# A four-layer gated cross-attention kernel: order of Gate's copy, loads, key row and constant products

### Which function is being tuned?

```python
def _L0_xattn_ref(q, k, v, Wq, bq, Wk, bk, Wv, bv, mask):
    query = q @ Wq + bq
    key_p = k @ Wk + bk
    value = v @ Wv + bv
    scores = jnp.einsum('btd,bsd->bts', query, key_p) / jnp.sqrt(dim_k)
    scores = jnp.where(mask[:, None, :] == 0, -jnp.inf, scores)
    weights = jax.nn.softmax(scores, axis=-1)
    return jnp.einsum('bts,bsd->btd', weights, value)
...
# layers 0 and 3: one head, then a mixture of 8 experts; layers 1 and 2: 16 heads, then a spectral and a ternary block
x = x + jnp.tanh(g_xattn[0]) * _L0_xattn_ref(_layernorm(x), ctx_1024, ctx_1024, ...)
x = x + jnp.tanh(g_ffn[0]) * _L0_ffn_ref(_layernorm(x), ...)
...
x = x + jnp.tanh(g_xattn[3]) * _L3_xattn_ref(ctx_1024, ctx_1024, _layernorm(x), ...)
x = x + jnp.tanh(g_ffn[3]) * _L3_ffn_ref(_layernorm(x), ...)
```

### What does the change do?

Seven things change. In each step of `one_gate` ScalarE copies Gate's turned rows before it computes the exponentials. The load of most of x is issued once the context has landed, and the context is issued behind two small loads. The weights of layer 0's key row are computed first, into a bank of their own, and VectorE copies them before it normalizes the first rows. VectorE normalizes the second batch before it takes the maxima of the first in layer 0. Layer 3's key row is split into three bf16 parts by GpSimd, which DMAs lay on three partitions of browT, and one bf16 product over three rows adds it to the scores. Fewer constant products are issued: 8 for 15, 2 for 4, none for 12 at the start; 6 for 8 and 15 for 18 in steps of layer 3 (`FILL`), 9 for 12 and 5 for 22 behind it.

```diff
-FILL = {0: {0: 6}, 3: {5: 8, 6: 14, 7: 18}}
+FILL = {0: {0: 6}, 3: {5: 6, 6: 14, 7: 15}}
...
+        c.at = 15360
+        kpart = c.take(NB * SK, dt=BF16)
...
             sp.dma_start(W["v0"][:, :, :], d["Wv0"]).then_inc(load["values"], 16)
+            sp.wait_ge(load["ctx"], 16)
             sp.dma_start(x[:, 4:, :], d["x"][:, 4:, :]).then_inc(load["x"], 16)
...
+            for p in range(3):
+                sp.wait_ge(su["parts"], p + 2)
+                sp.dma_start(browT[p:p + 1, 0, :], kpart[0:1, :]).then_inc(load["parts"], 16)
...
+                def key_part(p):
+
+                    if p == 0:
+                        g.wait_ge(su["krow"], 2)
+                        g.wait_ge(multi["s_ps"], 2 * NB)
+                    else:
+                        g.wait_ge(load["parts"], 16 * (p + 1))
+                    g.tensor_copy(kpart[0:1, :], krow[0:1, :])
+                    g.drain().then_inc(su["parts"], 1)
+                    if p < 2:
+                        g.tensor_tensor(krow[0:1, :], krow[0:1, :], kpart[0:1, :], ALU.subtract)
+                        g.drain()
...
+                    if NB <= s < NB + 3:
+                        key_part(s - NB)
+                    elif s == NB + 3:
+                        g.wait_ge(load["parts"], 16 * 4)
...
-            fill(psum[7], 15)
+            fill(psum[7], 8)
...
-            fill(psum[7], 4)
+            fill(psum[7], 2)
             pe.wait_ge(su["wT_sb"], 2)
             pe.wait_ge(load["cols"], 16)
+            column(psum[7][:, 0:KC], WT[:, 1], COL["q0"]).then_inc(su["col_ps"], 1)
             product(psum[4], WT[:, 1], WT[:, 0]).then_inc(su["B_ps"], 1)
             column(psum[5][:, 0:KC], WT[:, 0], COL["k0"])
-            column(psum[5][:, KC:2 * KC], WT[:, 1], COL["q0"])
...
-                    else:
-                        pe.wait_ge(su["krow"], 1 + L // 3)
+                    elif L == 0:
+                        pe.wait_ge(su["krow"], 1)
+                    else:
+                        pe.wait_ge(load["parts"], 16 * 4)
                     o = psum[3][:, 0:TB * SK].rearrange("p (t n) -> p t n", t=TB)
-                    mm(o, onesf[0:1, :], bcast(krow[0:1, k * SK:(k + 1) * SK], 1, TB), True, False)
+                    if L == 0:
+                        mm(o, onesf[0:1, :], bcast(krow[0:1, k * SK:(k + 1) * SK], 1, TB), True, False)
+                    else:
+                        mm(o, ones[0:3, :], bcast(browT[0:3, 0, k * SK:(k + 1) * SK], 1, TB), True, False)
...
                     if n == 3:
-                        fill(psum[3], 12)
+                        fill(psum[3], 9)
...
                     if L == 0:
-                        fill(psum[7], 12)
                         pe.wait_ge(load["values"], 32)
                         keys_values(0)
...
                         fill(psum[3], 40)
                         pe.wait_ge(gt["moved"], 16 * NT)
-                        fill(psum[3], 22)
+                        fill(psum[3], 5)
...
-            act.dma_start(ctxT[:, :, :], d["ctxT"]).then_inc(load["ctx"], 16)
             act.dma_start(tg[:, :], d["g"].partition_broadcast(P)).then_inc(load["tiny"], 16)
             act.dma_start(m0_i[0:1, :], d["m0"]).then_inc(load["tiny"], 16)
+            act.dma_start(ctxT[:, :, :], d["ctxT"]).then_inc(load["ctx"], 16)
...
+                        if 2 <= s:
+                            take_gate_z(s - 2)
                         if s < NB:
                             exps(s)
-                        if 2 <= s:
-                            take_gate_z(s - 2)
...
                         first_stats()
+                        v.wait_ge(su["col_ps"], 1)
+                        V.tensor_copy(wkb, psum[7][:, 0:KC]).then_inc(su["col_sb"], 1)
                         first_rows()
-                        v.wait_ge(su["col_ps"], 1)
-                        V.tensor_copy(wkb, psum[5][:, KC:2 * KC])
+                        v.wait_ge(su["col_ps"], 2)
...
-                        if s < NB:
+                        if s < NB and (L or s):
                             shift(s)
...
                             normalize(one, s + 1, 0, z)
+                        if s == 0 and L == 0:
+                            shift(0)
```

More of the change, by code:

```diff
@@ L998, in _ @@
             pe.wait_ge(su["B_sb"], 3)
-            pe.wait_ge(su["col_sb"], 2)
+            pe.wait_ge(su["col_sb"], 3)
             pe.wait_ge(sh["x"], T // 512 * 2 + 1)
@@ L1380, in main @@
                     if L == 0:
-                        act.wait_ge(su["col_sb"], 1)
+                        act.wait_ge(su["col_sb"], 2)
                         take_k(0)
@@ L1425, in _ @@
             copy(W["v0"][:, :, :], psum[0].rearrange("p (m n) -> p m n", m=KC)).then_inc(su["B_sb"], 1)
-            act.wait_ge(su["col_ps"], 2)
+            act.wait_ge(su["col_ps"], 3)
             copy(wkb, psum[1][:, 256:256 + KC])
```

### Where does the old version spend its time?

One profiled execution on the slowest core, in us unless ns is written; L12 is line 12 of the kernel. 1 busy time (PEld: TensorE's weight loads), 2 busy tenths in 40 slices (PEclk: granted clock), 3 DMA queues, 4 the chain that ended last, 5 costly groups with the idle time before them and its releaser, 6 DMA issues.

```text
span 895.3 us, 15721 instructions
## 1 busy us (share of the span) xinstructions
PE 855.6 (96%) x6100; PEld 669.5 (75%) x6108; DVE 461.7 (52%) x1240; ACT 326.6 (36%) x628; POOL 210.3 (23%) x241
## 2 busy tenths in 40 slices
PE   8999999999999998889999999988999999999997
PEld 7776665678888876667777777755777779988886
DVE  2773676500132306577777777766998786000000
ACT  2434122112322222555555645646554441112121
POOL 1121233020434310000100101114665116112212
PEclk9997999999999999899999999999999999999999
DMA  7031911014746338000000000000000012336451
GB/s 238 25 130 36 303 76 50 25 53 165 231 156 198 112 95 300 1 2 1 2 2 1 2 1 1 2 1 1 2 1 2 30 42 91 125 115 201 146 167 22
DMA packets 33877, 70.64 MB, mean 79 GB/s; under 512 B 9218, under 2 KB 23946, under 8 KB 28939
## 3 DMA queue, kind: packets, MB, share of 16 engines
q1 hardware_dynamic: 26937, 59.92, 18.8%
q0 software_dynamic: 6144, 8.31, 4.8%
q10 hardware_dynamic: 722, 1.39, 0.4%
HBM read 54.98 MB, written 14.80 MB: 78 GB/s over the span
## 4 chain that ended last, share of the span: by engine, by line
PE 88%; DVE 6%; ACT 3%; issue 2%; DVEq 1%; POOL 0%; POOLq 0%; ACTq 0%
PE banks L618 80%; DVE small L2018 2%; PE banks L1127 2%; PE banks L1206 1%; ACT arena L1308 1%; PE banks L954 1%; PE banks L1141 1%; ACT arena L1360 1%; PE banks L714 1%; PE banks L1020 1%; ACT arena L1489 1%; PE banks L1165 1%; ACT arena L1504 0%; DVE arena L2058 0%; DVE small L1647 0%
## 5 line engine op out<-in xcount | busy, mean ns | idle before, releaser
L618 PE MATMUL banks<-arena 32*120 32x256 f32 (+6 forms) x1808 | 160.1, 378 | 7.2 <-DVE small L2018 4.2
L1308 ACT ACTIVATE arena<-banks 128x512 f32<-128x512 f32 (+4 forms) x185 | 106.8, 597 | 163.1 <-PE banks L1091 34.3
L618 PEld LDWEIGHTS banks<-arena 32*120 32x120 f32 (+5 forms) x1808 | 99.6, 164 | 38.4 <-issue 19.0
L618 PE MATMUL banks<-ffw,arena 128*128 128x256 bf16 (+2 forms) x632 | 116.7, 338 | 0.5 <-issue 0.2
L618 PE MATMUL banks<-arena,ew 128*128 128x256 f32 x512 | 113.3, 379 | 1.4 <-ACT arena L1308 1.4
L618 PE MATMUL banks<-ew,arena 128*128 128x256 f32 x512 | 113.2, 379 | 0.0
L618 PEld LDWEIGHTS banks<-arena,ew 128*128 128x128 f32 x512 | 97.1, 190 | 15.0 <-ACT arena L1308 1.8
L618 PEld LDWEIGHTS banks<-ew,arena 128*128 128x128 f32 x512 | 96.2, 190 | 12.5
L618 PEld LDWEIGHTS banks<-ffw,arena 128*128 128x128 f16 (+1 forms) x640 | 84.5, 135 | 23.8 <-issue 2.4
L2018 DVE TENSOR_REDUCE small<-banks 128x16 f32<-128x1920 f32 x32 | 69.1, 2158 | 23.6 <-PE banks L618 23.6
L1965 DVE TENSOR_SCALAR arena<-banks,arena 128x256 f32<-128x256 f32 x16 | 7.1, 479 | 120.7 <-PE banks L618 120.7
(11 more groups left out here) (244 smaller groups left out, 1309.8 us busy)
## 6 DMA issues: line engine op xcount, KB each, us to landing
ew<-in_w SPq DMA_DIRECT2D x32, 1024.0 KB, 7.2
xrow<-arena SPq DMA_DIRECT2D x1, 2064.0 KB, 20.9
arena<-xrow SPq DMA_DIRECT2D x8, 258.0 KB, 4.3
zrow<-arena SPq DMA_DIRECT2D x8, 256.0 KB, 2.2
ffw<-in_shared SPq DMA_DIRECT2D x2, 1024.0 KB, 6.4
acc<-x SPq DMA_DIRECT2D x4, 512.0 KB, 3.5
ffw<-in_tern SPq DMA_DIRECT2D x2, 1024.0 KB, 8.2
out<-x SPq DMA_DIRECT2D x8, 256.0 KB, 2.0
```

The source lines that it names most:

```text
L618: return pe.matmul(o, l, r, start=a, stop=b)
L1308: return nc.scalar.activation(o, i_, ACT.Copy)
```

### How fast was the old version?

| | before |
|---|---|
| time, median of 3 (lowest to highest) | 892.33 us (891.32 to 895.99) |
| time of the profiled execution | 897.07 us |
| its span in the profile | 895.3 us |
| PE (matmul) busy | 855.6 us, 96% |
| PEld (weight load) busy | 669.5 us, 75% |
| DVE (VectorE) busy | 461.7 us, 52% |
| ACT (ScalarE) busy | 326.6 us, 36% |
| POOL (GpSimd) busy | 210.3 us, 23% |
| mean granted TensorE clock | 0.987 |

### Did it help?

Faster: a run takes 1.4% less time than it did.

| | before | after |
|---|---|---|
| time, median (lowest to highest) | 892.3 us (891.32 to 895.99) | 882.02 us (877.02 to 882.53) |
| ratio, 95% interval | | 0.9858 (0.9822 to 0.9893) |
| time and span of the profiled execution | 897.07, 895.3 us | 881.88, 880.2 us |
| PE busy | 855.6 us | 841.5 us |
| mean granted clock of the profiled execution | 0.987 | 0.990 |

By the medians the change takes 10.3 us off; the ratio is taken over the single executions and is not that of the medians (0.9885), and by it the gain is some 12.7 us. The two profiled executions lie 15.1 us apart in span, because the one of before is at the slow end of its kernel; the two traces therefore have to be compared stretch by stretch, and each stretch with its granted clock.

A forecast was written before the change was run, and what follows sets the result against it. At both ends TensorE waits little, so matmul time ahead of the first real work and waits recurring per batch count. The sum 4.2 + 2.5 + 1.5 + 1 + 1 = 10.2 us gives 882 us, range 875 to 890.

The forecast's parts named there:

- Start: Ahead of the first keys: fewer constant products, no key-row wait for VectorE, transposes from 6.12 to about 5.3 us; 4.2 us.
- First layer: First gated layer: in five batches TensorE's 0.5 us wait for ScalarE goes with Gate's copy ahead of the exponentials; 2.5 us.
- Last layer: Last gated layer: the copy order gives about 1.5 us, the key row as one bf16 pass 1 us of some 3.5.
- Behind the last layer: Before the last experts: 17 constant products go, but rows arriving by DMA start the experts, so only 1 us.
- The rival by the clock: Gaps at the start and before the last experts each bring 12 us at half clock, 6 us lost each; about 895 us; slower 0.07.
- The other theory: Experiments' rival: the gain is mainly the half clock at 66 to 79 us, spared by denser batches; no chance given.

### Why was the prediction right, and where its terms were off?

The forecast was 882 us, from a sum of 10.2 us; measured were 882.02 and, in a second comparison, 880.81 us, 10.3 and 12.4 us under the kernel before (by the ratios, which go by single executions, 12.7 and 13.7). The main cause is the one named: waits and constant products that stood on the path in four stretches were taken off it. The traces give 4.0 us at the start, 2.2 in the first gated layer, 3.2 in the last one up to the read-back, and 2.85 behind it, 12.3 us together.

- **Start, forecast 4.2 us from fewer constant products and one wait less: right.** The first keys start at 12.04 us for 16.01. With the old constant products put back alone they started at 16.79, up to 1.4 us of it because the first ones ran slower in that execution. What the sum didn't say is that the loads had to change with it: with the old order of the loads alone, TensorE waited 3.38 us for the row added to the values, and the kernel took 886.26 us, 5.4 more than the whole change. The constant products of before had covered that wait: there the row landed at 14.9 us and they ended at about 16. By the Trainium skill ("DMA: Bandwidth & Descriptors", "Issuing engines are not separate DMA queues") transfers issued by different engines share the same 16 DMA engines. The traces agree: the row, issued by ScalarE at 3.2 us, landed 7.7 us later where SyncE held back the bulk of x and the loads behind it, and 11.9 us after its issue with the old order of the loads.
- **First layer, forecast 2.5 us: right in kind, one wait too many.** The forecast took all five waits of 0.5 us for ScalarE for waits behind Gate's copy. Four were, and went: the four periods between the first and the fifth logits took 25.78 us for 28.02, and 28.03 with the copy put behind the exponentials again. The fifth, 0.47 us ahead of a product of the values, stayed. That 2.2 us came out is four waits of 0.51 and 0.2 us that the forecast did not have.
- **Last layer, forecast 1.5 us for the copy and 1 for the key row: 3.2 us.** Up to its last Gate transposes the layer took 58.47 us for 62.12; with one part undone it was 1.0 us longer for the copy, 1.6 for the key row and 0.5 for the constant products. That VectorE's serial chain would take most of the key row's 0.4 us per batch was right in kind, if not in size: in full steps half of it, 0.2 us, was left. The product itself took 0.27 us for 0.67, not quite the third that was forecast.
- **Behind the last layer, forecast 1 us: 2.85 from the issue of the read-back. This is the term that was mis-sized.** The prediction had the rows from DRAM start the experts, so that fewer constant products would give little. In the kernel before, the 44 records of constant products that follow the last move outlasted the landing of the rows: the experts' transposes began 6.20 us behind the issue of the read-back, and 3.35 with the change. In three other traces, one of them of the whole change, TensorE waited for these rows and the transposes began 2.8 to 3.0 us behind it, and that is the rows' own time. The moves that precede the read-back vary too: taken from the last Gate transposes on, the gain is 2.4 us in one trace of the change and 1.8 in the other, in which the last move took 1.1 us longer to be known.
- **The rival by the clock, that fewer constant products bring falls at the start and before the last experts, 6 us each: it did not decide the outcome, but falls take part of the gain back.** Falls to half clock (1.2 GHz) were seen in the change at 194 to 201 us in one trace and at 717 to 728 in another, at 2.9 and 3.7 us each; of its ten executions six had a mean clock of 0.990 or 0.991, and of the twenty of the kernel before made beside the experiments only six had 0.991 or less. At a clock of 0.996 the kernel before took 891.2 to 892.6 us in eight executions and the change 879.3 in its only one, 12 to 13 us apart, about the sum of the stretches. So terms that were too small by some 2 us met a loss of up to 2 us in the medians that the sum left out, and that the forecast lies within 0.02 us of one median is luck.
- **The other theory, that the change mainly spares the half clock at 66 to 79 us in the trace of before: refuted.** With Gate's copy behind the exponentials again a short fall came back in that place and cost under 1 us, and 9.2 us of the gain remained. The execution of before that shows the long fall took 897.07 us, 4.8 more than its kernel's median.

Single parts hardly show in the medians. With Gate's copy behind the exponentials the kernel took 883.74 us. With the key row in f32 again it took 879.86 us, with the last layer's constant products put back 882.08, with those of the start 881.43: none of these three is clear of the 880.81 to 882.02 of the whole change, although each lengthened its stretch, by 1.6, 2.5 and 4.8 us. Their executions had mostly a higher clock (0.993 to 0.998, one at 0.991), and none was made beside the whole change's. VectorE's two reordered pieces of work were not undone alone. That fewer constant products and longer waits make the clock fall more often fits the half clock that the last layer shows in five of the six traces with fewer constant products there, and in neither of the two with the old number. It is not shown: the falls also come in other places, in every kernel, and differ from one execution to the next, and with the copy put back, which adds waits and no constant products, the clock was 0.994 to 0.997. A kernel with all constant products back and only the reordered work kept was not tried.

### What carries over to other kernels?

Before taking a filler off the path, look for the load that it hides: here the products and the order of the loads paid only together, 5.4 us hanging on the loads alone. Behind a filler, compare the time from the issue of the awaited DMA to its consumer with the landing time of that DMA; where the consumer starts just as the filler ends, the filler is the wait. And when single parts of a change move the median less than their stretch of the trace, compare executions of equal granted clock before calling a part useless.

### What did the runs show of the hardware?

An idle stretch of 3.38 us on TensorE was followed by half clock (a mean of 0.57 from 16 to 20 us), which added 1.6 us to the wait itself. A wait of 1.57 us for VectorE in the last layer was followed by about 10 us at 0.50 in one execution, 3.7 us lost, and by none in another of the same kernel with the same wait. One stretch of layer 0's experts took 11.27 us in one execution of the change, at half clock, and 8.33 in another, at full clock, behind the same short waits. Executions of this one kernel spread from 877 to 882.5 us, with mean clocks of 0.997 to 0.990.

The first constant products did not run at one speed: 30 records took 4.96 us in one trace and 6.38 in another, at a granted clock of 1.00 in both. From the start of GpSimd's last scatter to the issue of the read-back it took 2.6 us in the first trace of the change and 3.7 in the second.
